# Routing each batch inside the next round of attention

### Which function is being tuned?

```python
x = x + attn_a(layernorm(x), ...)   # 16 heads of 16, ALiBi, causal softmax, output projection
x = x + ffn(layernorm(x), ...)
x = x + attn_b(layernorm(x), ...)   # keys and values through a latent of 64, scores times exp(-0.01|i-j|)
x = x + ffn(layernorm(x), ...)

def ffn(xf):                        # T = 4096 tokens, E = 32 experts, I = 128
    scores = sigmoid(xf @ gate.T); sfc = scores + bias
    # the best 4 of 8 groups of experts, then the best 6 experts among them
    tw = 2.5 * chosen / (sum(chosen) + 1e-20)
    routed = sum over chosen e of tw[e] * ((silu(g_e) * u_e) @ dn_e.T)
    shared = (silu(xf @ sg.T) * (xf @ su.T)) @ sd.T
    return routed + shared
```

### Which lines change?

There is no route phase any more. The routing of batch n-1 is cut into stages (`rln`, `rscale`, `rxT`, `rlog`, `rchoose`, `rplace`, `rup`, `rrank`, `rdown`) that stand in the list of round n, in its second to fourth groups of heads. They use the three rotating PSUM banks of pass 1. The last batch's stages follow the last round. Its scatters are issued by GpSimd one round later still, from one row buffer `xr` instead of two. The stacks of queries and keys share their SBUF with the expert weights, which are therefore loaded behind the last scores. The residual stream is kept in memory: `xl` holds the batch that is normalised, `xa` the one that is summed, and `x_res` exists only in the second experts phase and in finish, which loads its parts to the weights' room with four buffers instead of five. The accumulating transfers of the experts' rows (`collect`) become seven per batch instead of six.

```diff
-def attention(nc, sem, decayed, x_res, ident, identb, maskb, w_dram, tab, qk_dram, m_dram,
-              owed=None, begin=None):
+def attention(nc, sem, decayed, ident, identb, maskb, w_dram, tab, qk_dram, m_dram, x_dram, stacks, w_exp,
+              run, rows, xs_dram, owed=None, begin=None):
...
             (1, 2): ([("y", 0)], [], []),
-            (1, 3): ([], [], [("v", 0)]),
-            (2, 1): ([], [("oT", 1)], []),
-            (3, 1): ([], [("oT", 2)], []),
-            (3, 2): ([], [], [("ln", 2)] * more),
-            (3, 3): ([], [], [("scale", 2)] * more),
+            (1, 3): ([("rln", 0)], [], [("v", 0)]),
+            (2, 0): ([("rscale", 0)], [], []),
+            (2, 1): ([("rxT", 0)], [("oT", 1)], []),
+            (2, 2): ([("rlog", 0)], [], []),
+            (2, 3): ([("rchoose", 0), ("rup", 0)], [], []),
+            (3, 0): ([("rchoose", 1)], [], [("ln", 2)] * more),
+            (3, 1): ([("rchoose", 2)], [("oT", 2)], []),
+            (3, 2): ([("rplace", 0), ("rup", 1)], [], []),
+            (3, 3): ([("rrank", 0), ("rdown", 0)], [], [("scale", 2)] * more),
...
+    end = [("oT", -1), ("onT", 0), ("y", 0), ("rln", 0), ("rscale", 0), ("rxT", 0), ("rlog", 0), ("rup", 0), ("rchoose", 0),
+           ("rchoose", 1), ("rchoose", 2), ("rplace", 0), ("rrank", 0), ("rup", 1), ("rdown", 0)]
...
+        qst = [[stack(f * G + g) for g in range(G)] for f in range(forms)]
+        kst = [stack(forms * G + g) for g in range(G)]
+        xl, xa = sb("xl", [P, TB, D]), sb("xa", [P, TB, D])
...
@@ sync
+            sp.wait_ge(s_mm, NP2 * B)
+            w_of = w_exp.rearrange("p (e n) -> p e n", e=E)
+            for c in range(DC):
+                sp.dma_start(w_of[:, :, c * 2 * FI:(c + 1) * 2 * FI],
+                             tab["gu"][:, c * P:(c + 1) * P, :].rearrange("e p n -> p e n")).then_inc(e_in, 16)
...
@@ gpsimd
             def collect(q, k):
-                wait_alone(pool, owed_in, 16 * (TOPK * (q - 1) + k))
-                nc.gpsimd.dma_start(x_res[:, bass.ds(q * TB, TB), :],
-                                    chosen_rows[:, bass.ds(q * TB, TB), k, :],
-                                    accum_op=ALU.add).then_inc(owed_in, 16)
+                if k == 0:
+                    wait_alone(pool, xn_ready, q)
+                    wait_alone(pool, xl_out, 16 * q)
+                    nc.gpsimd.dma_start(xl[:], x_rows(x_prev, q)).then_inc(owed_in, 16)
+                else:
+                    wait_alone(pool, owed_in, 16 * ((TOPK + 1) * (q - 1) + k))
+                    nc.gpsimd.dma_start(xl[:], chosen_rows[:, bass.ds(q * TB, TB), k - 1, :],
+                                        accum_op=ALU.add).then_inc(owed_in, 16)
...
+            def round_(n, first, second, more, last):
+                place_v(n, G - 1)
+                for i in range(2 * TB):
+                    if more and owed is not None and i <= TOPK:
+                        collect(n + 2, i)
+                    if not first and not second:
+                        scatter(n - 2, i // 2, i % 2 * (TOPK // 2), (i % 2 + 1) * (TOPK // 2))
+                if not first:
+                    route_roots(n - 1)
+                for g in range(1, G):
+                    if not last:
+                        place_v(n + 1, g - 1)
+                if more:
+                    roots(n + 2)
...
+            for i in range(TB):
+                scatter(B - 2, i, 0, TOPK)
+            route_roots(B - 1)
+            for i in range(TB):
+                scatter(B - 1, i, 0, TOPK)
...
@@ vector
+            def route_scale(m):
+                dve.wait_ge(rrstd_ready, m + 1)
+                wait(dve, sent, 16 * TB * TOPK * m)
                 for i in range(TB):
-                    st = nc.vector.tensor_scalar(xn[p][:, i, 0:D], x(n, i), mv[:, i, 0:1], rstd[:, i:i + 1],
+                    st = nc.vector.tensor_scalar(xr[:, i, 0:D], xa[:, i, :], rmv[:, i, 0:1], rrstd[:, i:i + 1],
                                                  ALU.subtract, ALU.mult)
-                st.then_inc(xn_ready, 1)
+                st.then_inc(xr_ready, 1)
```

More of the change, by code:

```diff
@@ L147, in attention, with stages @@
     QUARTER = ND // 4
-    def stages(g, d, first, last, more):
+    def stages(g, d, first, second, more, last):
         if d % QUARTER:
@@ L178, in banks_of, with plan_round @@
     def banks_of(stage, r):
-        if stage in ("ln", "scale"):
+        if stage in ("ln", "scale", "rln", "rscale", "rchoose", "rplace"):
             return []
-        return [(stage, r)] if stage in ("oT", "q", "k") else [(stage, i) for i in range(2)]
-    def plan_round(first, last, more):
+        if stage == "rup":
+            return [(stage, 2 * r), (stage, 2 * r + 1)]
+        return [(stage, r)] if stage in ("oT", "q", "k", "rlog", "rrank") else [(stage, i) for i in range(2)]
+    def plan_round(first, second, more, last):
         plan = []
@@ L190, in plan_round @@
                     plan.append(("mT", g + 1))
-                for stage, r in stages(g, d, first, last, more):
+                for stage, r in stages(g, d, first, second, more, last):
                     plan += banks_of(stage, r)
         return plan
-    KINDS = ((True, False, True), (False, False, True), (False, False, False), (False, True, False))
+    KINDS = ((True, False, True, False), (False, True, True, False), (False, False, True, False),
+             (False, False, False, False), (False, False, False, True))
     start = [("xT", 0), ("q", 0), ("q", 1), ("k", 0), ("k", 1), ("v", 0)]
@@ L424, in round_ @@
                     store_halves(n + 1)
+                if not first:
+                    load_sum(n - 1)
                 load_max(n, 2)
+                if more and owed is None:
+                    load_x(n + 2)
                 if not last:
@@ L432, in round_ @@
                     load_stack(n, 6)
[L434 to L438, removed]
+                if first and owed is not None:
+                    keep_x(1)
+                if more and owed is not None:
+                    keep_x(n + 2)
+                if not first:
+                    store_sum(n - 1)
+            round_(0, *KINDS[0])
             if begin:
@@ new lines, in ranks @@
+            def ranks(ring, m):
+                pe.wait_ge(mask_ready, m + 1)
+                bank = ring.take(pe, ("rrank", 0), (rank_read, m + 1))
+                for i in range(TB + 1):
+                    for k in range(min(i + 1, TB)):
+                        mm = nc.tensor.matmul(bank[:, i * E:(i + 1) * E], (before if k == i else ones)[:],
+                                              chosenb[:, k, :], start=k == 0, stop=k == min(i, TB - 1))
+                mm.then_inc(rank_mm, 1)
@@ L660, in round_ @@
             def round_(n, kind):
-                ring, (first, last, _) = rings[kind], kind
+                ring, (first, second, more, last) = rings[kind], kind
                 for g in range(G):
@@ L689, in _ @@
             pe.wait_ge(on_ready, G * B - 1)
-            stage(ring_end, B, "oT", -1)
-            stage(ring_end, B, "onT", 0)
-            stage(ring_end, B, "y", 0)
+            pe.wait_ge(radded, 2 * (B - 1))
+            for name, r in end:
+                stage(ring_end, B, name, r)
+            pe.wait_ge(cols_ready, 1)
+            banks = [ring_end.take(pe, ("tables", w), (rows_ready, 1)) for w in range(2)]
+            for w in range(3):
+                for q in range(TQ):
+                    at = (w // 2 * TQ + q) * TP
+                    mm = nc.tensor.transpose(banks[w % 2][0:1, at:at + TP], cols[0:TP, w, q:q + 1], ident[0:TP, 0:TP])
+            mm.then_inc(rows_mm, 1)
         @block.scalar
@@ L907, in _ @@
[L907 to L922, removed]
-                    nc.vector.tensor_tensor(x_res[:, 0:TB, :], part, x_res[:, 0:TB, :], ALU.add).then_inc(first_added, 1)
-                dve.wait_ge(first_added, TOPK)
-            stage(ring_start, -1, "ln", 1)
-            stage(ring_start, -1, "scale", 1)
-            dve.wait_ge(loaded, LOADED)
@@ L1251, in __call__, with choose @@
                     ins.then_inc(step, 1)
-                    wait_alone(dve, step, NSTEP * self.n + self.k)
-            def choose(n, at):
-                dve.wait_ge(th_ready, n + 1)
-                at(nc.vector.tensor_scalar(score[:], th[:], 0.5, 0.5, ALU.mult, ALU.add))
+                    wait_alone(dve, step, NSTEP * self.m + self.k)
+            ticks = {}
+            def choose(m, part):
+                if part == 0:
+                    ticks["now"] = Tick(m)
+                at = ticks["now"]
@@ new lines, in _ @@
+            if owed is not None:
+                dve.wait_ge(xl_in, 16)
+                dve.wait_ge(first_in, 16 * TOPK)
+                for k, part in enumerate(first_parts):
+                    wait(dve, first_added, k)
+                    nc.vector.tensor_tensor(xl[:], part, xl[:], ALU.add).then_inc(first_added, 1)
+                dve.wait_ge(first_added, TOPK)
```

(90 more changed lines are left out.)

749 lines of the change are left out of this document (357 added, 392 removed).

### What did one profiled run look like?

How to read it: one execution, slowest core, us unless ns; L and a number is a source line. 1 busy time by engine, 2 the same in 40 slices (tenths; PEclk the granted TensorE clock), 3 DMA queues, 4 the chain that set the end, 5 groups by cost and what they waited for, 6 DMA issues and landing times. The chain is left out here.

```text
span 2985.4 us, 57035 instructions
## 1 busy us (share of the span) xinstructions
PE 2401.6 (80%) x13700; PEld 1563.0 (52%) x13701; DVE 1603.4 (54%) x5716; ACT 1223.4 (41%) x2439; POOL 916.2 (31%) x980
## 2 busy tenths in 40 slices
PE   4899999966556999964899999999966664999970
PEld 2555555544334777752445555555534443777760
DVE  4566666635443555553566666666524542555547
ACT  2333333420003666660455555555530002666650
POOL 0000000017774555541111011100007774555540
PEclk7899999977777999985899999999976777999995
DMA  6334344363345555557566666764244335555549
GB/s 182 80 95 105 94 99 104 78 202 141 124 177 158 171 168 167 170 173 161 123 131 128 141 149 138 139 136 116 49 142 176 125 143 187 170 166 168 169 149 371
DMA packets 266433, 438.19 MB, mean 147 GB/s; under 512 B 33880, under 2 KB 168936, under 8 KB 266296
## 3 DMA queue, kind: packets, MB, share of 16 engines
q1 hardware_dynamic: 199968, 288.73, 35.7%
q0 software_dynamic: 62112, 143.71, 16.2%
q10 hardware_dynamic: 4224, 4.19, 0.4%
HBM read 246.45 MB, written 190.14 MB: 146 GB/s over the span
## 5 line engine op out<-in xcount | busy, mean ns | idle before, releaser
L1486 POOL DMA_INDIRECT ys<-ey,eplace x448 | 429.1, 958 | 399.6 <-ACT ey L1565 227.3
L1514 PE MATMUL ebg<-w_exp,exT 128*128 x1792 | 476.1, 388 | 21.9 <-ACT exT L1556 10.8
L745 ACT ACTIVATE pt_b<-s_b,sfac_b 128x512 f32<-128x512 f32 (+3 forms) x512 | 378.7, 790 | 257.6 <-PE s_b L567 256.4
L857 DVE CUSTOM_DVE_ANT_0 r_b<-r_b,dwin_b 128x512 f32<-128x512 f32 x512 | 344.0, 717 | 225.1 <-PE r_b L544 224.7
L1104 POOL DMA_INDIRECT xs<-rxn,idx x384 | 371.7, 968 | 170.9 <-issue 112.8
L1514 PEld LDWEIGHTS ebg<-w_exp,exT 128*128 128x128 f32 x1792 | 317.2, 190 | 123.6 <-issue 75.8
L857 DVE CUSTOM_DVE_ANT_0 r_a<-r_a,cwin_a 128x128 f32<-128x128 f32 (+3 forms) x512 | 238.6, 517 | 155.8 <-PE r_a L544 132.1
L1565 ACT ACTIVATE ey<-eby,ext 128x256 f32<-128x256 f32 x448 | 212.1, 473 | 185.5 <-PE eby L1526 181.8
L564 PE MATMUL s_b<-qst_b,kst_b 104*128 104x128 f32 (+3 forms) x1024 | 278.6, 366 | 7.7 <-DMA qst_b<-m 5.0
L1603 DVE COPY ehT<-ebh 128x128 f32<-128x128 f32 x448 | 130.8, 292 | 283.0 <-PE ebh L1521 282.5
L1526 PE MATMUL eby<-w_exp,ehT 128*128 x896 | 268.5, 382 | 0.4 <-issue 0.4
(11 more groups left out here) (213 smaller groups left out, 3539.1 us busy)
## 6 DMA issues: line engine op xcount, KB each, us to landing
ext<-xs SPq DMA_DIRECT2D x448, 160.0 KB
qst_b<-qk SPq DMA_DIRECT2D x128, 256.0 KB, 6.7
part<-ys SPq DMA_DIRECT2D x8, 3072.0 KB
x_res<-ys POOLq DMA_DIRECT2D x42, 512.0 KB, 6.2
qst_a<-qk SPq DMA_DIRECT2D x64, 256.0 KB, 4.8
kst_a<-qk SPq DMA_DIRECT2D x64, 256.0 KB, 5.2
w_exp<-in_gu SPq DMA_DIRECT2D x4, 4096.0 KB
qk<-hi_b SPq DMA_DIRECT2D x64, 256.0 KB
```

Of the source, the lines that this page charges most:

```text
L745: nc.scalar.activation(pt[d % 2][pair][:, :, q0:q1], sbank[pair][:, :, q0:q1], ACT.Exp, scale=sfac[:, f, kb:kb + 1] if decayed else 1.0).t ...
L857: nc.vector.tensor_tensor_reduce(out=bank[:, 0:cols], in0=bank[:, 0:cols], in1=other, scale=1.0, scalar=LOW, op0=ALU.mult if decayed else ...
L1486: nc.gpsimd.indirect_dma_start(ys_dram, bass.IndirectOffsetOnAxis(ap=at, axis=0), y[q % NB][:], None).then_inc(y_out[q % NB], 16)
L1514: mm = nc.tensor.matmul(bg[q % 2][:, :], xT[q % 2][:, c, :], w_exp[:, bass.ds(w + c * 2 * FI, 2 * FI)], start=c == 0, stop=c == DC - 1)
```

### How fast was the old version?

| | |
|---|---|
| time, median of 3 (range) | 2976.39 us (2975.56 to 2985.22) |
| the profiled execution's own time | 2987.1 us |
| its span | 2985.4 us |
| PE busy | 2401.6 us (80%) |
| DVE busy | 1603.4 us (54%) |
| ACT busy | 1223.4 us (41%) |
| POOL busy | 916.2 us (31%) |
| granted TensorE clock, mean | 0.885 |
| DMA, mean over the span | 147 GB/s |

### Did it help?

The kernel now needs 5.8% more time.

| | before | after |
|---|---|---|
| time, median (range) | 2977.42 us (2975.56 to 2985.22) | 3150.36 us (3144.18 to 3157.04) |
| ratio, 95% interval | | 1.0576 (1.0541 to 1.0611) |
| span of the profiled execution | 2985.4 us | 3154.6 us |
| PE busy | 2401.6 us (80%) | 2428.7 us (77%) |
| POOL busy | 916.2 us (31%) | 924.2 us (29%) |

A forecast was written before the change was run, and what follows sets the result against it. Routing was taken as latency and queue bound, attention as TensorE bound. -606 + 198 (TensorE work) + 70 (stalls) + 260 (tails) = -78 us, or 2898 us; about 13 us of idle time gave 2885 us, range 2800 to 2955.

The forecast's parts named there:

- the two route phases, 606 us: Both routing phases, 305 + 301 us, latency and queue bound, vanish as such; seven of eight batches move into attention rounds.
- The tail: After each layer's attention: 119 us, plus about 25 us of chain, less some 15 us overlap; about 130 us, 260 in all.
- the expert weights fit beneath it: Expert weights, now loaded after the last scores, were to fit beneath each layer's tail of about 130 us.
- 25 us lie between the last two batches' scatters: In each tail, one row buffer instead of two puts about 25 us of the last batch's chain between the last two scatters.
- TensorE's own work: Routing in attention rounds: 157 us shrinks to about 113 us; seven eighths, 99 us per layer, adds 198 us in all.
- the stalls: In-order stalls of new stages on three shared banks and VectorE's step chain: 5 us in each of 14 rounds, 70 us.
- 13 us of slack: The first attention leaves TensorE some idle time that can take about 13 us of the added work.
- The step that failed: A batch's 24 scatters were put at 30 us of GpSimd's time; the tail was the old phase less six scatters, 119 us.
- Loads of the residual stream are small: The residual stream's loads were called small and given no figure in the sum.
- The counter-case, 3095 us: GpSimd's seven transfers and 24 scatters before a second-layer round's root delay VectorE, TensorE: 15 us in 14 rounds; slower 0.09.

The follow-up runs named there:

- all three repairs of order: Changed kernel with xa's load ahead of the halves' store, batch 1's store at round 0's start in layer 2, scatters beside the gather's first four transfers: 3062.28 us.

### Why was the prediction wrong?

The prediction said 2885 us, 92 us faster; the kernel took 3150.4 us, 173 us slower. It was wrong in the direction. In short: the two route phases, 606 us, are replaced by tails of 260 us, and the rest, 346 us, was expected to exceed what the attention rounds would lose. It did not: the rounds lost 523.5 us.

**The main cause of the outcome** is that the attention rounds had almost no room for the routing. Per layer, 7 of the 8 rounds carry a batch, and they may each grow by 362.4/14 = 25.9 us before all that the shorter tails save is used up. In the profile they grew by about 35 us in the first layer (70.8 to 105.7) and 48 us in the second (96.4 to 144.1). The 523.5 us, split up by runs that left something out or moved it:

| part | layer 1 | layer 2 | sum, us | shown by |
|---|---|---|---|---|
| what remains: the stages, with the residual stream's own traffic | 143.3 | 201.7 | 345.0 | scatters out and both transfers early, against before |
| scatters inside the rounds | 58.5 | 69.2 | 127.7 | all scatters left out |
| places of the residual stream's transfers | -4.9 | 48.1 | 43.2 | a load and a store moved ahead, on top of no scatters |
| the later start of layer 2's scores | | 7.6 | 7.6 | the two profiles |

What remains is 24.6 us in each of 14 rounds and uses up 345 of the 362 us. That it is mostly the stages is read from rounds of the changed kernel that have them and no scatters: 17.4 us more than before in the first layer, 31 us in the second. No run took the stages out. The scatters and the places of the transfers turn a change of about nothing into a slower one. The split between these two depends on the order in which they are taken away: with the transfers moved first, the places are worth 76 us and the scatters 95.

**The tail was right in size, and partly by luck.** It was put at 130 us per layer, from the old phase less six batches' scatters; it measured 132.0 and 127.7 us, so that the saving of 362 us (346 foreseen) came. But the prediction held that the expert weights fit beneath it, and that 25 us lie between the last two batches' scatters. In both layers 54 us lie there, and the weights are a cause. Their three loads stand ahead of the last batch's load in SyncE's list, and VectorE waited 46.7 and 43.1 us for that load. Without it the row buffer could have been written once the scatters before had been issued, at most some 25 us earlier per layer; this is an estimate from the first tail (last of them issued at 846 us, buffer written at 873 us), and no run here moved the load.

**TensorE's own work was nearly right, the stalls were under-sized, and the clock of the old instructions had no term.** The work was put at 14 us a round, by scaling the route's instructions to the full clock; its four largest groups measure 14.9 us in a round of the first layer at a clock of 0.96. With 5 us of stalls a round added and 13 us of slack taken off, the stages were to cost 255 us in all; what remains in the table is 345. In the first layer's round without scatters the step was 17.4 us, 13.5 of it busy time, close to the 19 expected. In the second layer's it was 31 us, 23 of it busy time. TensorE had run there at a granted clock of 1.00 with 2.1 us of idle time a round; with the stages in its list it idled 11 to 15 us a round and the clock was 0.88 to 0.95, even with the scatters out and the loads early, and 0.87 to 0.88 with 19 to 32 us idle in the changed kernel. So the price of the stages in a list without room was their own time, the idle time around them and a slower clock for the rest. Taking work out gave back less than its time: leaving out half of the shared expert's contraction, 5.6 us of busy time a round by its instructions' rows, gave back 3.3 us a round, while the clock of the compared round of the first layer was granted lower (0.92 against 0.96). How the idle time splits between VectorE's chain and the three shared banks, no run here separates.

**The step that failed** is the one that had no term: the sum counted the 24 scatters of a batch only in the tail, and put the batches that scatter inside rounds at nothing, without a reason. GpSimd has room there, but the DMA engines have less. In the first third of a round they carry the stores and loads of the stacks, and their mean share in a round of the second layer was already 0.67 before. With the scatters in, a 512 KB load that landed after 7.5 us in the first layer's round without scatters took 16.6 us in a later one. With all scatters left out it took 6.5 us, and rounds fell by 11 us in the first layer and 14 us in the second, 127.7 us in all. The Trainium skill, page "DMA: Bandwidth & Descriptors", section "Issuing engines are not separate DMA queues", says that transfers started by different engines run on the same 16 DMA engines and interleave. The traces agree for this load: the scatters start from GpSimd's queue and the load from SyncE's, and its time more than doubled. The loads of the stacks, 256 KB each, took no longer by their median, and in the second layer part of the 14 us is VectorE's wait for GpSimd's root and for the row buffer. Placement did not help against this: with the load of the sum moved ahead of the stores, the kernel took 3138.4 us, 12 us less, as TensorE's wait passed from the sum to the stacks.

**"Loads of the residual stream are small" was wrong as well.** The transfers of the residual stream are small in bytes. But one store of a gathered batch stood at the end of round 0 of the second layer, the gather of the next batch waited 95.7 us for it, and VectorE, with TensorE behind it, stood for 55.6 us. With that store at the start of the round (and the sum's load early), the kernel took 3076.6 us, 62 us less than with the sum's load early alone.

**The counter-case, 3095 us, had the direction, and a part of the mechanism.** It named GpSimd's gather of seven transfers with 24 scatters, delaying VectorE by 15 us in each of 14 rounds. It happened in three rounds of the second layer. There GpSimd computed the routing's root 13 to 16 us after its input was ready, once its last scatter had been issued, and VectorE waited 14.3, 11.1 and 12.1 us, the last 4.5 to 5.7 us of each until the scatters had left the row buffer. In the first layer VectorE waited for scatters only 1.0 us in all, and the scatters issued before the rest of the gather brought 14 us, not 210 (14 rounds of 15 us). That its time lies nearer to the measured time is luck for the most part. Slower was given a chance of 0.09; the trace of before has TensorE busy 94.3 of 96.3 us in a round of the second layer, which should have weighed more.

Added up, the forecast missed the difference of the two profiled spans, 169 us more, by 261 us. The parts are, to rounding, the stages and what goes with them 90 us, the scatters 128, the places 43, the later start of the second layer's scores 8 and the experts phases 8, less 16 us that the tails gave back beyond the forecast.

### What carries over to other kernels?

Before work moves under another phase, count what each round there has left on every resource it uses: TensorE's idle time, the DMA engines' busiest stretch and the places in the in-order lists. Here 25.9 us a round was the break-even, and the moved stages with their loads and stores took 24.6 even without scatters. Price such work at more than its own instructions: in a list with 2 us of idle time a round, about 15 us of added instructions made a round some 30 us longer, and 17 us longer in one with 4 us of idle time. If a wait is removed by moving a transfer ahead and the round keeps its length, the place alone was not the limit. A term that comes out right can hide a wait that nobody looked for: look at what the engines wait for there too.

### What did the runs show of the hardware?

The granted clock of TensorE was lower in rounds with more idle time. In the second layer it was 1.00 with 2.1 us of idle time in a round of 96.4 us. It was 0.95 and 0.93 with 12.2 and 11.3 us in two rounds of 126 us (no scatters, transfers early), and 0.87 to 0.88 with 19 to 32 us in 140 to 149 us. The sum of the idle time does not fix it: with all three repairs of order, rounds of the second layer with 18.1 and 18.7 us of idle time had 0.91 and 0.84. The traces have two levels, 1.0 and 0.5 of full speed (2.4 and 1.2 GHz); the figures are means over them.

With work taken out of TensorE's list, the clock was lower in the first layer. With half of the shared expert's contraction left out, its round 1 had 79.1 us of busy time at 0.92, against 81.9 us at 0.96 with all of it, and its rounds 2 to 5 had 0.82 to 0.86 against 0.87 to 0.89. Over whole executions the mean was 0.855 to 0.862 against 0.865 to 0.870, in four of each. In the second layer's rounds 2 to 5 it was not lower (0.87 to 0.90 against 0.87 to 0.88). A single round says little: with scatters out and transfers early, the same round 1 with all of its work had 0.93.

Behind 12.6 MB of weights in one issuing list, a 512 KB load landed 20.2 us after its issue, and it was issued only when the weights' loads had been, 29.5 us after the first of them.
